# Loads in order of use, router steps between the additions, and half of the scatters moved to the next stage

### What is the reference?

```python
h = relu(einsum('td,ndf->ntf', flat, shared_w1) + shared_b1)      # 2 shared experts, 2048 tokens, 512 wide
out = flat + einsum('ntf,nfd->td', h, shared_w2) + shared_b2.sum(0)
scores = sigmoid(flat @ centroids.T) + bias                        # 16 routed experts
vals, idx = top_k(scores, 4)
gating = zeros.at[arange(T)[:, None], idx].set(vals); gating = gating / clip(gating.sum(-1), 1e-8)
...                                                                # routed experts, attention
k_geo = rope(k_geo)                                                # keys of the attention, part of "keys" below
```

### What does the change do?

Four things are moved; no arithmetic is added or taken away. (1) The loads: the router's small inputs come first, then the first block of the input, then the weights of the first expert, then the other blocks and the rows; the weights of the second expert follow when the first pair is done, after the rows. The low part of the first weights is made by VectorE instead of GpSimd. (2) TensorE takes the logits of block 1 behind the hidden layer of k = 0, those of blocks 2 and 3 and the turn behind that of k = 1. (3) VectorE's chain of the router is cut into `ranks(b)`, `gates`, `places` and `shares`, one step before the additions of each k up to 5; the counts move from k = 2 to k = 5. (4) Of the 64 scatters, 32 stay in the shared stage (10, 11 and 11 behind k = 5, 6, 7), and 32 go to the keys stage, 8 behind each of its four rotations. The places of all tokens are written choice by choice, and the scatters wait only for the choice that they use.

```diff
@@ shared_experts_stage
         def _(sp):
+            env.sync(sp)
             for b in range(TB):
                 ...
                 if b == 0:
-                    env.sync(sp)
+                    sp.dma_start(raw[:], A["moe_shared"][0, :, :]).then_inc(s_raw, 16)
                     sp.dma_start(b1[:], A["moe_b1"]).then_inc(s_b1, 16)
+            env.sync_fill(sp)
             sp.dma_start(y[:], rows_dram.rearrange("(t p) d -> p t d", p=P)).then_inc(s_rows, 16)
-            for g in range(G):
-                if g:
-                    sp.wait_ge(s_w, g)
-                sp.dma_start(raw[:], A["moe_shared"][g, :, :]).then_inc(s_raw, 16)
+            sp.wait_ge(s_w, 1)
+            sp.dma_start(raw[:], A["moe_shared"][1, :, :]).then_inc(s_raw, 16)
         ...
         def _(pool):
-            weights_lo(0)
             for k in range(G * TB):
                 ...
-                if k == 0:
-                    weights_lo(1)
+                if k == 1:
+                    pool.wait_ge(s_whi, 2)
+                    nc.gpsimd.tensor_tensor(w[1][LO][:], raw[:], f32(w[1][HI][:]), ALU.subtract).then_inc(s_w, 1)
                 env.pool_step(pool, k)
         ...
         def _(act):
             weights_hi(0)
-            env.scalar(act)
             for k in range(G * TB):
+                for b in ((0,), (1,), (2, 3))[k] if k < 3 else ():
+                    env.sigmoid(act, b)
                 ...
-                if k == 0:
+                if k == 1:
                     weights_hi(1)
         ...
         def _(dve):
-            env.vector(dve)
-            dve.wait_ge(s_rows, 16)
+            env.prepare(dve)
+            dve.wait_ge(s_whi, 1)
+            nc.vector.tensor_tensor(w[0][LO][:], raw[:], f32(w[0][HI][:]), ALU.subtract).then_inc(s_w, 1)
             for k in range(G * TB):
+                env.vector_step(dve, k)
+                if k == 0:
+                    dve.wait_ge(s_rows, 16)
                 for tt in range(TPB):
         ...
         def _(pe):
-            env.tensor(pe, s_parts)
-            for k in range(G * TB):
+            env.logits(pe, 0, s_parts[0])
+            hidden(0)
+            env.logits(pe, 1, s_parts[1])
+            hidden(1)
+            env.logits(pe, 2, s_parts[2])
+            env.logits(pe, 3, s_parts[3])
+            env.turn(pe)
+            down(0)
+            for k in range(2, G * TB):
                 hidden(k)
                 env.tensor_step(pe, k)
-                if k:
-                    down(k - 1)
+                down(k - 1)
             down(G * TB - 1)
@@ top4_router
+        def vector_step(dve, k):
+            if k == 0:
+                dve.wait_ge(s_lg, TB + 1)
+                nc.vector.tensor_tensor(sc[:], ps, bias[:].unsqueeze(1).to_broadcast([P, NT, E]), ALU.add)\
+                  .then_inc(s_read, 1)
+                dve.wait_ge(s_read, 1)
+            if k < 4:
+                ranks(k)
+            if k == 3:
+                gates(dve)
+            if k == 4:
+                places(dve)
+            if k == 5:
+                shares(dve)
         def tensor_step(pe, k):
-            if k == 2:
+            if k == 5:
                 pe.wait_ge(s_sel, 1)
         ...
         def pool_step(pool, k):
-            if k == 4:
+            if k == 5:
                 pool.wait_ge(s_fill, 16)
-                pool.wait_ge(s_pos, 1)
-            if k >= 4:
-                for t in range(4 * (k - 4), 4 * (k - 4) + 4):
-                    for s in range(TOP):
-                        nc.gpsimd.indirect_dma_start(
-                            ...
+            if k >= 5:
+                for n in (range(0, 10), range(10, 21), range(21, 32))[k - 5]:
+                    pool.wait_ge(s_pos, n // NT + 1)
+                    scatter(pool, n).then_inc(s_scat, 16)
             if k == 7:
-                pool.wait_ge(s_scat, 16 * NT * TOP)
+                pool.wait_ge(s_scat, 16 * 32)
@@ keys_values_stage
                 nc.gpsimd.tensor_tensor(rot[b % 2][:], t1[b % 2][:], t2[b % 2][:], ALU.add).then_inc(s_rot, 1)
+                for n in range(32 + 8 * b, 32 + 8 * b + 8):
+                    keep.scatter(pool, n).then_inc(s_scat, 16)
+            pool.wait_ge(s_scat, 16 * 32)
```

More of the change, by code:

```diff
@@ L225, in _ @@
         def _(pool):
-            def weights_lo(g):
-                pool.wait_ge(s_whi, g + 1)
-                nc.gpsimd.tensor_tensor(w[g][LO][:], raw[:], f32(w[g][HI][:]), ALU.subtract).then_inc(s_w, 1)
-            weights_lo(0)
             for k in range(G * TB):
@@ L1392, in sync, with sync_fill, prepare @@
                 sp.dma_start(dst[:], src).then_inc(s_in, 16)
+        def sync_fill(sp):
             sp.wait_ge(s_zero, 1)
             sp.dma_start(idx_dram.rearrange("(p a) o -> p (a o)", p=P), zero[:]).then_inc(s_fill, 16)
-        def vector(dve):
-            link = Chain(dve, s_c)
+        link = Chain(nc.vector, s_c)
+        def prepare(dve):
             nc.vector.memset(zero[:], 0.0).then_inc(s_zero, 1)
@@ L1402, in vector, with ranks, gates @@
             nc.vector.tensor_tensor(cen[LO][:], raw[:], f32(cen[HI][:]), ALU.subtract).then_inc(s_cen, 1)
[L1403 to L1417, removed]
+            link(nc.vector.tensor_copy(keep.ids[:], ids))
+        def ranks(b):
+            part = sc[:, 4 * b:4 * b + 4, :]
+            g4, e4 = (m[:].rearrange("p t (i j) -> p t i j", j=E) for m in (gt, eq))
+            other = part.unsqueeze(2).to_broadcast([P, 4, E, E])
+            own = part.unsqueeze(3).to_broadcast([P, 4, E, E])
+            link(nc.vector.tensor_tensor(g4, other, own, ALU.is_gt))
+            link(nc.vector.tensor_tensor(e4, other, own, ALU.is_equal))
+            link(nc.vector.tensor_tensor(eq[:], eq[:], lower[:].rearrange("p i j -> p (i j)").unsqueeze(1)
+                                         .to_broadcast([P, 4, E * E]), ALU.mult))
+            link(nc.vector.tensor_tensor(gt[:], gt[:], eq[:], ALU.add))
+            link(nc.vector.tensor_reduce(rank[:, 4 * b:4 * b + 4, :], g4, AX.X, ALU.add))
+        def gates(dve):
             nc.vector.tensor_scalar(sel[:], rank[:], float(TOP), None, ALU.is_lt).then_inc(s_sel, 1)
@@ L1424, in vector, with places @@
             link(nc.vector.tensor_tensor(sc[:], sc[:], red[:].unsqueeze(2).to_broadcast([P, NT, E]), ALU.mult))
+        def places(dve):
             dve.wait_ge(s_cnt, 1)
@@ L1444, in vector, with shares @@
                 link(nc.vector.tensor_reduce(red[:], prod, AX.X, ALU.add))
-                link(nc.vector.tensor_copy(keep.pos4[:, s, :], red[:]))
+                nc.vector.tensor_copy(keep.pos4[:, s, :], red[:]).then_inc(s_pos, 1)
+                dve.wait_ge(s_pos, s + 1)
+        def shares(dve):
+            for s in range(TOP):
+                link(nc.vector.tensor_scalar(mine, rank[:], float(s), None, ALU.is_equal))
                 link(nc.vector.tensor_tensor(prod, mine, sc[:], ALU.mult))
@@ L1452, in vector, with sigmoid, logits, turn @@
             link(nc.vector.tensor_scalar(flat[1][:, 0:MT], flat[1][:, 0:MT], float(E - 1), None, ALU.min))
[L1453 to L1462, removed]
+            link(nc.vector.tensor_copy(keep.expert[:], flat[1][:, 0:MT]))
+        def vector_step(dve, k):
[12 more added lines that the diff above has]
+                shares(dve)
+        def sigmoid(act, b):
+            act.wait_ge(s_lg, b + 1)
+            nc.scalar.activation(lgT[b], yb[b][0:E, :], ACT.Sigmoid).then_inc(s_lgT, 1)
+        def logits(pe, b, s_part):
+            if b == 0:
+                pe.wait_ge(s_cen, 1)
+            pe.wait_ge(s_part, 32)
+            for c in range(KC):
+                for n, (p, q) in enumerate(PASSES):
+                    last = nc.tensor.matmul(yb[b][0:E, :], cen[p][:, c, :], keep.xn[q][:, TPB * b:TPB * b + TPB, c, :],
+                                            start=(c == 0 and n == 0), stop=(c == KC - 1 and n == 2))
+            last.then_inc(s_lg, 1)
+        def turn(pe):
+            pe.wait_ge(s_lgT, TB)
+            for t in range(NT):
+                last = nc.tensor.transpose(ps[:, t, :], lgT[t // TPB][:, t % TPB * P:(t % TPB + 1) * P], ident[0:E, 0:E])
+            last.then_inc(s_lg, 1)
         def tensor_step(pe, k):
-            if k == 2:
+            if k == 5:
                 pe.wait_ge(s_sel, 1)
@@ L1472, in pool_step, with scatter @@
         def pool_step(pool, k):
-            if k == 4:
+            if k == 5:
                 pool.wait_ge(s_fill, 16)
-                pool.wait_ge(s_pos, 1)
-            if k >= 4:
-                for t in range(4 * (k - 4), 4 * (k - 4) + 4):
-                    for s in range(TOP):
-                        nc.gpsimd.indirect_dma_start(
-                            out=idx_dram, out_offset=bass.IndirectOffsetOnAxis(ap=keep.pos4[:, s, t:t + 1], axis=0),
-                            in_=ids[:, t:t + 1], in_offset=None).then_inc(s_scat, 16)
-            if k == 7:
-                pool.wait_ge(s_scat, 16 * NT * TOP)
```

(17 more changed lines are left out.)

### Where does the old version spend its time?

One profiled execution on the slowest core, in us unless ns is written; L12 is line 12 of the kernel. 1 busy time (PEld: TensorE's weight loads), 2 busy tenths in 40 slices (PEclk: granted clock), 3 DMA queues, 4 the chain that ended last, 5 costly groups with the idle time before them and its releaser, 6 DMA issues. The chain is left out here.

```text
span 2262.6 us, 34573 instructions
## 1 busy us (share of the span) xinstructions
PE 1862.6 (82%) x10272; PEld 1514.9 (67%) x10272; DVE 1249.9 (55%) x2155; ACT 794.6 (35%) x1666; POOL 893.5 (39%) x644
## 2 busy tenths in 40 slices
PE   3399999999999698894536883786699999997996
PEld 2189999999999333342215662676598899985775
DVE  5145555555555588987418311355365666564887
ACT  3122222222222245643203110234366666662121
POOL 0512121121211254445205275021577777773554
PEclk7589999999999898997768896787899999998998
DMA  6420101010111401222380013200478887885564
GB/s 221 173 77 29 57 28 56 28 56 28 46 38 48 155 20 55 70 79 80 118 310 28 1 48 109 110 1 1 172 276 278 278 281 280 284 283 199 180 207 149
DMA packets 97647, 279.17 MB, mean 123 GB/s; under 512 B 13506, under 2 KB 15136, under 8 KB 94240
## 3 DMA queue, kind: packets, MB, share of 16 engines
q1 hardware_dynamic: 80320, 228.29, 28.9%
q0 software_dynamic: 17248, 49.86, 6.7%
HBM read 210.39 MB, written 67.71 MB: 123 GB/s over the span
## 5 line engine op out<-in xcount | busy, mean ns | idle before, releaser
L619 DVE TENSOR_TENSOR rffn_h<-rffn_ps_hidden,rffn_silu 128x128 f32<-128x128 f32 x272 | 79.4, 292 | 301.4 <-ACT rffn_silu L592 301.4
L592 ACT ACTIVATE rffn_silu<-rffn_ps_hidden 128x128 f32<-128x128 f32 x272 | 75.6, 278 | 458.7 <-PE rffn_ps_hidden L667 458.7
L628 DVE TENSOR_TENSOR rffn_y<-rffn_ps_y,rffn_y 128x512 f32<-128x512 f32 x272 | 188.0, 691 | 3.0 <-PE rffn_ps_y L686 1.1
L667 PE MATMUL rffn_ps_hidden<-rffn_w0h,rffn_xsh 128*128 x544 | 156.7, 288 | 7.3 <-issue 4.6
L561 POOL TENSOR_TENSOR rffn_w1l<-rffn_raw,rffn_w1h 128x768 fp32r<-128x768 f32 x32 | 59.2, 1851 | 254.4 <-ACT rffn_w1h L581 254.4
L667 PE MATMUL rffn_ps_hidden<-rffn_w0h,rffn_xsl 128*128 x544 | 154.5, 284 | 0.0
L667 PE MATMUL rffn_ps_hidden<-rffn_w0l,rffn_xsh 128*128 x544 | 153.9, 283 | 0.0
L667 PE MATMUL rffn_ps_hidden<-rffn_w1h,rffn_xsl 128*128 x544 | 153.9, 283 | 0.0
L667 PE MATMUL rffn_ps_hidden<-rffn_w1h,rffn_xsh 128*128 x544 | 153.6, 282 | 0.0
L667 PE MATMUL rffn_ps_hidden<-rffn_w1l,rffn_xsh 128*128 x544 | 153.1, 281 | 0.0
L561 POOL TENSOR_TENSOR rffn_w0l<-rffn_raw,rffn_w0h 128x768 fp32r<-128x768 f32 x32 | 58.8, 1840 | 221.2 <-ACT rffn_w0h L581 221.2
(11 more groups left out here) (618 smaller groups left out, 5905.9 us busy)
## 6 DMA issues: line engine op xcount, KB each, us to landing
moe_raw<-in_moe_w SPq DMA_DIRECT2D x47, 769.5 KB
moe_raw<-in_moe_w SPq DMA_DIRECT2D x47, 768.0 KB, 5.4
rffn_raw<-in_ffn_w SPq DMA_DIRECT2D x16, 1536.0 KB, 6.8
ys<-moe_y SPq DMA_DIRECT2D x47, 512.0 KB
xs<-route_zero SPq DMA_DIRECT2D x17, 256.0 KB
rffn_x_in<-xs SPq DMA_DIRECT2D x17, 256.0 KB, 3.1
ys<-rffn_y SPq DMA_DIRECT2D x17, 256.0 KB, 2.0
y<-in_x SPq DMA_DIRECT2D x4, 1024.0 KB
```

The lines of the kernel that those rows point to most:

```text
L592: nc.scalar.activation(sil[n % 2][:], hb[n % 2][:, 0:P], ACT.Silu).then_inc(s_sil, 1)
L619: nc.vector.tensor_tensor(h32[n % 2][:], hb[n % 2][:, P:GU], sil[n % 2][:], ALU.mult).then_inc(s_h32, 1)
L628: nc.vector.tensor_tensor(y[:, t, :], yb[n % 2][:], y[:, t, :], ALU.add).then_inc(s_yadd, 1)
L667: last = nc.tensor.matmul(hb[n % 2][:], xs[p][:, c, t * P:(t + 1) * P], w[j][q][:, bass.ds(mine + c * GU, GU)], start=(c == 0 and m == 0), ...
```

### How long did it take before?

| | us |
|---|---|
| median of 3 runs (lowest, highest) | 2266.08 (2265.18, 2269.56) |
| profiled execution, its own time | 2264.35 |
| span of that execution | 2262.6 |
| TensorE busy in the span | 1862.6 (82%) |
| VectorE busy | 1249.9 (55%) |
| GpSimd busy | 893.5 (39%) |
| first load of the shared stage issued | 1147.48 |
| last addition of the shared stage starts | 1376.61 |
| first load of the keys stage issued | 1396.45 |
| first load of the stage behind it issued | 1461.20 |

### What happened to the run time?

Faster: a run takes 2.6% less time than it did.

| | before | after |
|---|---|---|
| median, us (lowest, highest; 4 runs each) | 2265.63 (2264.55, 2269.56) | 2209.08 (2202.04, 2213.94) |
| profiled execution, its own time | 2264.35 | 2202.04 |
| span of that execution | 2262.6 | 2200.2 |
| shared stage, first load to first load of the keys | 1147.48 to 1396.45: 248.97 | 1145.94 to 1330.14: 184.20 |
| keys stage, to the first load behind it | 1396.45 to 1461.20: 64.75 | 1330.14 to 1404.59: 74.45 |

The ratio of the times is 0.9742, 95% interval 0.9720 to 0.9764: the change makes the kernel 56.6 us faster by the medians. Inside the profiles the shared stage is 64.8 us shorter and the keys stage 9.7 us longer, together 55.1 us.

The account below looks back on a forecast made before the run. TensorE was taken to be held up less by its own work than by what comes before and beside it. Shared stage 65 us less, keys 11 us back: 54 us less, 2212 us (2200 to 2234 in 8 of 10 cases).

Parts of the forecast that it names:

- The hidden layer starts earlier: Start of the shared stage: with the first weights behind one input block, the hidden layer starts near 1168, 29 us earlier.
- The ratio given for that: Loads of the shared stage: about 13.9 MB took 40 us before; about 3.9 MB now in front, weights landing at 1162.
- The subtraction on VectorE: Before the first hidden layer: making the low part of the first weights on VectorE takes an estimated 3.4 us.
- The wait of 19.9 us: Shared stage: TensorE's wait for an addition behind the router chain goes, as steps of at most 12 us fit into 16.
- GpSimd's scatters end the stage sooner: End of the shared stage: last 11 scatters end some 5 us later, 10 us of draining, next stage near 1331.
- The turn with its waits: TensorE in the shared stage: the turn of the logits with its wait adds about 5 us.
- The low clock: TensorE at the start of its shared-stage matmuls: the low clock adds about 5 us.
- the drain behind them: Between the last scatters and the next stage: 10 us of draining, as before.
- The keys give 11 us back: Keys stage: three rotations and 24 scatters stand before the fourth rotation, beginning near 1451; the matmuls behind lose 11 us.
- The sum: Both stages together: 65 us less in the shared stage minus 11 us in the keys is 54 us.

### Why was the prediction right?

The prediction said 2212 us (2200 to 2234), faster; measured were 2209.08 us, 0.9742 of the kernel before (0.9720 to 0.9764). Its steps, one by one:

- **The hidden layer starts earlier because its weights no longer queue behind the input and the rows.** Foreseen was a start near 1168 instead of 1197.38; it came at 1166.71, in a stage that itself began 1.5 us earlier. The weights landed by 1160.4 (foreseen 1162), which is 14.5 us into the stage, as foreseen. The ratio given for that, 3.9 of 13.9 MB in 40 us, makes only 11.3 us; the loads ran at 307 GB/s up to that point, and at 361 before. The subtraction on VectorE took 3.36 us (foreseen 3.4). With the weights behind the rows again and all else as changed, the shared stage was 23.5 us longer and the kernel took 2230.72 us. The earlier load put alone into the kernel before brought 13.6 us in that stage (2249.73 us in all), and there all four blocks' logits and their turn still stood in front of the hidden layer, which started 13.3 us after its weights were ready.
- **The wait of 19.9 us for additions behind the router's whole chain on VectorE goes.** It went: TensorE is busy for 105.23 us on end while VectorE does 69.35 us of router steps and additions. The longest step, the places, took 13.4 us (1265.84 to 1279.25) and not at most 12; its four additions then ran in a row, and TensorE still did not wait. With the chain whole again TensorE waited 31.6 us for it and the kernel took 2240.95 us. The cut was worth more than the 19.9 us: in the new order the chain starts behind two hidden layers instead of just before them, so less matmul work is left to run beside it.
- **GpSimd's scatters end the stage sooner.** Foreseen was the next stage at 1331; it began at 1330.14, before at 1396.45. With all 64 scatters in the shared stage its end came 41.4 us later (2239.38 us in all), close to the price of 32 scatters at 0.97 + 0.30 us. Terms inside this step were mis-sized and cancel. The last additions came near 1320, not 1316: TensorE waited 3.4 us at k = 7 for a low part that GpSimd began 5.5 us after its input was ready, behind a batch of scatters, a term that the sum did not have. The turn with its waits took TensorE 4.2 us (foreseen 5). The low clock, foreseen as 5 us at the start, came in three places: ten matmuls at the start, eight behind the turn and eight behind the wait at k = 7 ran at 0.43 us apiece instead of 0.23, at the lower level of the clock (1.2 GHz; granted clock 0.51, 0.73 and 0.62 over these stretches). That is an estimated 2.0, 1.6 and 1.6 us. The last scatters ended 3.0 us behind the additions, not 5, and the drain behind them took 6.2 us, not the 10 us taken over from before. That this end was met within 1 us is in part luck.
- **The keys give 11 us back.** They gave 9.7: the fourth rotation began 11.0 us later in its stage (54.2 instead of 43.2 us), behind 24 scatters, and TensorE's wait for the pooled keys that it places rose from 5.4 to 14.8 us. With no scatters beside the keys that wait was 5.4 us again and the stage 64.50 us, as before. The other 1.3 us were made up: from the start of the fourth rotation to the placing it took 2.6 us instead of 4.0, as VectorE had made the low parts for the pooled values in the meantime.
- **The sum.** 65 - 11 = 54 us were foreseen; the two stages give 64.8 - 9.7 = 55.1 us in the profiles, and the medians 56.6.

The main cause of the outcome is that three things that followed each other on the way to the end of the shared stage were taken off it: late weights (23.5 us in that stage when put back), the chain of the router (31.8 us) and half of the scatters (41.4 us, less 9.95 us in the keys). Put back one at a time they sum to 86.7 us net, more than the 55.1 that all bring together. They overlap. By the traces, in the kernel before the logits of three blocks ran while TensorE would have waited for the late weights anyway, and a router chain that starts later is exposed longer when only the rest of the change is in. Two parts of the change were not undone alone: the new place of the logits in TensorE's order, and the low part of the first weights made by VectorE (3.36 us, where GpSimd took 6.67).

One rule of the Trainium skill bears on the router steps (SBUF — State Buffer, "Who interferes with whom"): a VectorE instruction with two SBUF inputs contends with a GpSimd instruction that reads SBUF; the ports that they share are an exclusive lock, and the order of issue decides which of the two is held up. The trace agrees. The first comparison of the ranks, alone 1.22 us, took 5.20 us when it began beside GpSimd's subtraction of the second weights:

```profile
1195.06 6.71 POOL L233 TENSOR_TENSOR shared_w1l<-shared_raw,shared_w1h 128x3072 fp32r<-128x3072 f32 x1 [1.83 <-ACT shared_w1h L240]
1197.65 5.20 DVE L1420 TENSOR_TENSOR shared_greater<-shared_scores 128x1024 f32<-128x1024 f32 x1
1202.89 1.23 DVE L1421 TENSOR_TENSOR shared_equal<-shared_scores 128x1024 f32<-128x1024 f32 x1
...
1210.33 1.22 DVE L1420 TENSOR_TENSOR shared_greater<-shared_scores 128x1024 f32<-128x1024 f32 x1
```

It ended 1.1 us after GpSimd's instruction did (1202.85 against 1201.77), about its own length. It cost no time here, as TensorE did not yet wait for the additions behind it.

### What carries over to other kernels?

Look for what stands in front of the first matmul of a stage in two queues at once, the load queue and the engine's own program order: moving the load alone brought 13.6 us here, and the hidden layer came 29 us earlier only when the logits moved too. A chain of small vector steps is free when each piece fits between two additions that the matmuls wait for, and costs its exposed length when it stands whole in front of the first of them. Work that is not needed at a barrier can go to the next stage, but it delays that stage's own short steps where it stands in front of them: here 24 of the 32 moved scatters stand in front of the fourth sum of 1.3 us, and 9.7 of the 41.4 us that the 32 had freed were given back. All 32 behind that sum would not have fitted: at 1.27 us each they are 40.6 us, and in the kernel before the stage ends some 20 us after it. Other splits were not tried.

### What did the runs show that was not expected?

The time from the end of the last scatter to the next stage was not the same everywhere: 10.0 us in the kernel before and 10.6 us with its weights early (16 scatters in the last batch), 8.2 us with 22 in the last batch in the new order, and 6.0 to 6.2 us in the three kernels with 11. The number in the last batch alone does not order these. In the kernel before the DMA share is 0.00 for the last 8.3 us of this time, and in the changed kernel for the last 5.1 us, so no transfer that the profile shows is under way there. Whether the order of the tokens or the count in flight sets it was not tried.
